# Order of VectorE's guard copy and output normalisation among the maxima in the second attention

### Which function is being tuned?

```python
x = layernorm(x + first_attention(x))     # 16 heads, queries of the largest norms alone
# second: 8 heads of 16; projections by token segment e = 0..3, of widths m = 128 >> e
xn = layernorm_w(x[:, seg_e])
q, k, v = (xn[..., :m] @ w[:, :m].T + b for w, b in ((q_w, q_b), (k_w, k_b), (v_w, v_b)))
attn = softmax(q @ k.T * 128 ** -0.5)     # (b, 8 heads, 1024, 1024)
out  = (attn @ v)[..., :m] @ o_w[:m, :m].T + o_b[:m] + x[:, seg_e]
x = layernorm(x + out)
```

### What was edited?

In `second_layer` of VectorE's program, within each unit the guard copy moves from ahead of the second query tile's maxima to behind them, and the output normalisation moves from ahead of the third tile's maxima to behind them. No instruction is added or removed, and the programs of the other engines are as before.

```diff
@@ -1217,14 +1217,14 @@
                     if ahead:
                         maximum(seg, u + AHEAD, 0)
                     slot(seg, 2 * u)
+                    if ahead:
+                        maximum(seg, u + AHEAD, 1)
                     if seg.has(u + 1):
                         guard_copy(seg, u + 1)
                     if ahead:
-                        maximum(seg, u + AHEAD, 1)
+                        maximum(seg, u + AHEAD, 2)
                     if u > 0:
                         norm_outputs(seg, u - 1)
-                    if ahead:
-                        maximum(seg, u + AHEAD, 2)
                     slot(seg, 2 * u + 1, [lambda: maximum(seg, u + AHEAD, 3)] if ahead else [])
                 norm_outputs(seg, n - 1)
```

### What does the profiler show before the change?

One profiled execution on the slowest core, in us unless ns is written; L12 is line 12 of the kernel. 1 busy time (PEld: TensorE's weight loads), 2 busy tenths in 40 slices (PEclk: granted clock), 3 DMA queues, 4 the chain that ended last, 5 costly groups with the idle time before them and its releaser, 6 DMA issues.

```text
span 1298.6 us, 29872 instructions
## 1 busy us (share of the span) xinstructions
PE 1001.5 (77%) x10052; PEld 451.6 (35%) x10052; DVE 1002.3 (77%) x2729; ACT 658.7 (51%) x1165; POOL 366.4 (28%) x342
## 2 busy tenths in 40 slices
PE   0417676576756767488788999989898998999995
PEld 0213334343433434244443333333232342333332
DVE  6487998579986799679976877769776787677872
ACT  0433435843366524755444566655465554566663
POOL 2525931349122671235600122001500015000000
PEclk9997868686778867689878999999898998999997
DMA  1111121130211212122232113131042110411110
GB/s 33 49 49 62 45 83 53 39 105 32 101 42 53 79 41 94 39 80 94 72 140 83 34 45 121 47 103 51 18 148 81 55 51 25 140 54 64 35 50 17
DMA packets 50721, 84.65 MB, mean 65 GB/s; under 512 B 8049, under 2 KB 21376, under 8 KB 50560
## 3 DMA queue, kind: packets, MB, share of 16 engines
q1 hardware_dynamic: 50560, 82.60, 19.3%
HBM read 42.76 MB, written 26.87 MB: 54 GB/s over the span
## 4 chain that ended last, share of the span: by engine, by line
PE 48%; DVE 31%; issue 11%; ACT 5%; DMA 2%; POOL 1%; SPq 1%; DVEq 0%; POOLq 0%; ACTq 0%
PE vbank L1351 14%; PE mbank L1321 13%; PE sbank L1339 9%; DVE mx_halves L1035 5%; ACT q_slots L805 3%; PE ybank L1260 3%; DVE max_sb L1031 3%; DVE sel_t L1020 3%; PE xbank L1284 3%; DVE sel L1011 2%; DVE cmp L963 1%; DVE fin_in L1101 1%; PE ybank L1427 1%; DVE stats L1091 1%; DVE found L975 1%
## 5 line engine op out<-in xcount | busy, mean ns | idle before, releaser
L770 ACT ACTIVATE probs<-sbank 128x512 f32<-128x512 f32 (+1 forms) x768 | 435.7, 570 | 369.5 <-PE sbank L1339 362.1
L1035 DVE TENSOR_REDUCE mx_halves<-mbank 128x1 f32<-128x512 f32 (+1 forms) x640 | 413.2, 681 | 66.8 <-PE mbank L1321 65.1
L1321 PE MATMUL mbank<-keys,queries 128*128 128x512 bf16 (+1 forms) x768 | 307.2, 428 | 45.5 <-DVE mx_halves L1035 42.0
L1351 PE MATMUL vbank<-probs,values 128*32 128x128 f32 (+1 forms) x6144 | 330.4, 290 | 8.2 <-ACT pv_sb L792 5.9
L1339 PE MATMUL sbank<-queries,keys 128*128 128x512 bf16 (+1 forms) x768 | 300.4, 392 | 46.1 <-ACT probs L770 28.7
L722 POOL TENSOR_SCALAR sel<-iota_u,pos_col 128x204 bf16<-128x204 bf16 x240 | 196.4, 836 | 275.3 <-DVE pos_col L1001 143.9
L1351 PEld LDWEIGHTS vbank<-probs,values 128*32 128x32 f32 x6144 | 126.5, 111 | 283.5 <-ACT probs L770 169.1
L729 POOL TENSOR_TENSOR var<-mv,eps_t 128x8 f32<-128x8 f32 x12 | 2.4, 201 | 533.5 <-DVE mv L1095 533.5
L1321 PEld LDWEIGHTS mbank<-keys,queries 128*128 128x128 bf16 (+1 forms) x768 | 76.2, 111 | 181.0 <-issue 100.8
L1031 DVE TENSOR_SCALAR_CACHE_REDUCE max_sb<-max_sb 102x512 bf16<-102x512 bf16 x128 | 82.7, 679 | 53.9 <-ACT max_sb L786 53.8
L1339 PEld LDWEIGHTS sbank<-queries,keys 128*128 128x128 bf16 x768 | 78.2, 102 | 85.2 <-ACT probs L770 35.8
(11 more groups left out here) (143 smaller groups left out, 948.2 us busy)
## 6 DMA issues: line engine op xcount, KB each, us to landing
pos_b<-positions SPq DMA_DIRECT2D x32, 408.0 KB
k_parts<-k_part SPq DMA_DIRECT2D x48, 256.0 KB, 2.9
keys<-k_parts SPq DMA_DIRECT2D x64, 192.0 KB, 2.6
values<-v_all SPq DMA_DIRECT2D x32, 256.0 KB, 2.8
q_parts<-q_part SPq DMA_DIRECT2D x24, 256.0 KB, 2.7
queries<-q_parts SPq DMA_DIRECT2D x32, 192.0 KB, 2.9
values<-v_all SPq DMA_DIRECT2D x32, 128.0 KB, 2.6
attention<-att SPq DMA_DIRECT2D x7, 512.0 KB, 3.4
```

Of the source, the lines that this page charges most:

```text
L770: act.activation(probs[:, kt % RING, 0:L.nq], sbank[kt % 2][:, 0:L.nq], ACT.Exp, scale=L.scale).then_inc(exp_done, 1)
L1035: dve.tensor_reduce(to, mbank[(2 * q + c) % M_BANKS][0:L.qw, :], AX_X, ALU.max).then_inc(max_red, 1)
L1321: pe.matmul(mbank[(2 * q + c) % M_BANKS][0:L.qw, :], queries[:, s, c0:c0 + L.qw], keys[:, s, c * 512:c * 512 + 512], start=True, stop=True ...
L1351: ins = pe.matmul(vbank[VW * g:VW * g + VW, 0:w], values[:, s, c:c + VW], probs[:, kt % RING, g * w:g * w + w], start=(kt == 0), stop=(kt ...
```

### How long did it take before?

| quantity | value |
|---|---|
| median of 3 runs | 1301.12 us (1298.15 to 1304.15) |
| profiled execution, its own time | 1300.3 us |
| profiled execution, span | 1298.6 us |
| mean granted TensorE clock, share of full speed | 0.872 |
| busy over the span: TensorE, VectorE, ScalarE, GpSimd | 1001.5, 1002.3, 658.7, 366.4 us |
| busy from 1150 to 1210 us (inside the second attention): TensorE, VectorE, ScalarE | 59.01, 46.51, 36.74 of 60 us |
| guard copies (line 1054) from 740 to 1290 us | 59, median 212 ns |

### What did the forecast say?

TensorE was taken to bound the second attention. Longer transpose waits of 12 us plus about 3 us, less 2.7 us, left about 12, cut to 10 for overlap: 1311 us, range 1301 to 1320.

### Faster or slower?

Slower: a run takes 1.6% more time than it did.

The changed kernel takes 1323.08 us (median of 4 runs, 1319.91 to 1328.42) against 1300.19 us in the same session: ratio 1.0159, 95% interval 1.0126 to 1.0192. It is 22.9 us slower. Its profiled execution took 1322.09 us, with a span of 1320.3 us and a mean granted clock of 0.865.

The account below looks back on a forecast made before the run.

Parts of the forecast that it names:

- the wait that was named as its cause: Second attention: TensorE's output transpose shares a bank with the guard rows and waited nine times for the guard copy, 13.0 us.
- Units without other VectorE work unchanged: Quiet units of the second attention: copy about 0.5 us later, ending near 1142.67, just before the output transpose at 1142.80.
- Filling VectorE's idle time saves almost nothing: Second attention: putting the second tile's maxima into VectorE's idle wait for the guard transpose saves at most 2.7 us.
- Nine waits of the transpose grow by 1.3 us each, 12 us: Units where normalisation delays VectorE: two maxima (1.27 us) now precede the guard copy, lengthening each output-transpose wait; 12 us.
- Five more late copies lose about half of it, 3 us: Of 14 late guard copies, five had slack before the output transpose and lose perhaps half of 1.3 us each; about 3 us.
- Cut to 10 for overlap in some units: Second attention: the about 12 us left after taking off 2.7 us is cut to 10 for overlap in some units.

### Why was the prediction wrong in size and right in kind?

The prediction was 1311 us with a range of 1301 to 1320; the kernel took 1323.08, 22.9 us more than before instead of about 10. The direction held, and so did the wait that was named as its cause. Terms of the sum were mis-sized, and the term for the clock was missing.

The main cause of the loss is this: VectorE's guard copy (0.2 us, out of PSUM) and TensorE's output transpose share one PSUM bank, and TensorE cannot pass the transpose until VectorE has made the copy. In units in which other VectorE work already delays the copy, the change puts two more maxima ahead of it. From 740 us on TensorE stands 29.2 us at the transpose instead of 13.0, and one more such wait just before grew by 1.2; a lower clock adds matmul time. With the copy put back ahead of the maxima in just the units with other VectorE work in front of it, the kernel took 1303.3 us (1.0012 of the kernel before), the stands fell to 16.1 us, and the mean granted clock over the second attention was back at 0.97. With the transpose two steps later on TensorE, the copy's place was worth 3.8 us instead of 22.

Point by point:

- *Units without other VectorE work unchanged.* Right: 7.64 us from one output transpose to the next in both kernels.
- *Filling VectorE's idle time saves almost nothing.* Right: at most the 2.7 us that TensorE waited for the maxima, and these did vanish.
- *Nine waits of the transpose grow by 1.3 us each, 12 us.* Nearly right: they grew by 0.84 to 1.21 us, 10.2 us in all. A tenth, at 734 us, lies ahead of the window that was read, which began at 740, and grew by 1.20.
- *Five more late copies lose about half of it, 3 us.* Too small: their new waits are 1.61, 1.10, 1.07, 1.08 and 1.10 us, 6.0 in all. Four of these copies had ended 0.06 us ahead of the transpose, which is no slack worth the name; the fifth had ended 0.48 us ahead, and got the wait of 1.61. That "the wait was zero" was read as "there was room".
- *Cut to 10 for overlap in some units.* Wrong: almost nothing overlapped. The added waits came through as idle time of TensorE: 16.2 us less the 2.7 that vanished are 13.5, against 13.3 measured.
- *No term for the clock.* This is the largest miss: the same 5211 matmuls of the second attention were busy 522.19 us instead of 514.52, 7.7 us longer, as the mean granted clock over it went from 0.97 to 0.95.

The terms as measured make 10.2 + 1.2 + 6.0 - 2.7 + 7.7 = 22.4 us. The spans of the two profiled executions differ by 21.7 us, and the changed kernel was 0.84 us ahead when it came to the first of these waits, so 22.5 us were lost from there on.

The clock term can be watched behind the first of the new stands, 1.61 us that end at 745.48. This is the busy time from 746 to 749 us, before and then after; the columns are window and length, the busy time of TensorE, its weight loads, VectorE, ScalarE and GpSimd with their instructions, the granted clock, DMA share and GB/s:

```profile
746.00:749.00 3.00, 3.00 (x32) 0.81 (x30) 2.80 (x7) 1.97 (x4) 0.48 (x1) 1.00 0.01 1
```

```profile
746.00:749.00 3.00, 3.00 (x23) 0.58 (x22) 1.36 (x5) 1.20 (x2) 0.13 (x1) 0.51 0.00 1
```

TensorE is busy throughout in both, but has 23 matmuls in the window instead of 32, at about half of the full clock, which is the 1.2 of the two levels of 1.2 and 2.4 GHz. Each kernel had one slow stretch shortly before as well (a granted clock of 0.50 from 740 to 742 us before, and from 736 to 738 after), so this one comes on top. The timeline of the changed kernel there shows two score matmuls one step apart, and one at the full clock again:

```profile
746.88 0.63 PE L1339 MATMUL sbank<-queries,keys 128*128 128x512 bf16 x1
...
748.43 0.63 PE L1339 MATMUL sbank<-queries,keys 128*128 128x512 bf16 x1
...
749.80 0.38 PE L1339 MATMUL sbank<-queries,keys 128*128 128x512 bf16 x1
```

A step takes 1.55 us here, and 0.89 at the full clock (1157.78 less 1156.89 in a unit without other VectorE work), so 0.66 of 1.55 us, 43%, is lost. The Trainium skill, on the page "TensorE: Matmul & The Clock Gate", section "Terms", puts the penalty of a stretch at a reduced clock at about its length times (1 - K/N), which is one half at its half rate of 4/8; the 43% of this trace come near it. That the added stands brought the added slow stretches fits the order of events here, and both fell back when the copy was put back in the units with other VectorE work (16.1 us of stands, a clock of 0.97). But no run moved the stands and the clock apart, so the split into 13.3 us of idle time and 7.7 us of longer matmul time is read from the trace, not shown by an experiment.

### What carries over to other kernels?

When VectorE waits for TensorE and TensorE hardly waits for VectorE, as here, do not expect much from filling VectorE's idle time; ask instead which of its small copies frees something on the bounding engine, and keep that copy first in every unit in which VectorE may be late. Before putting work ahead of such a copy, count all units in which the copy came late, not only those in which a wait is listed: a copy that ends just in time has no slack, and four such copies here cost 1.07 to 1.10 us each. Begin the window at the first unit that the change touches. Then add a term for the clock: here 17.4 us of added stands came with 7.7 us of longer matmul time.

### What did the hardware show that was not expected?

In the changed kernel a short stand was followed by a slow stretch. TensorE stood 1.61 us up to 745.48, and from 746 to 749 us the granted clock was 0.51, with score matmuls of 0.63 us instead of 0.38. In the unit behind it TensorE stood 1.10 us up to 755.90, and the score matmul at 757.40 took 0.38 us, so a stand does not always bring one:

```profile
755.90 0.33 PE L1364 MATMUL xbank<-ident,pv_sb 128*128 128x128 f32 x1 [1.10 <-DVE g_row L1054]
...
757.40 0.38 PE L1339 MATMUL sbank<-queries,keys 128*128 128x512 bf16 x1
```
